# Cross-attention on one core: in the odd steps all dealt pieces stand between the first and the second pair

**Profiler page.** How to read it: one execution, slowest core, us unless ns; L and a number is a source line. 1 busy time by engine, 2 the same in 40 slices (tenths; PEclk the granted TensorE clock), 3 DMA queues, 4 the chain that set the end, 5 groups by cost and what they waited for, 6 DMA issues and landing times.

```text
span 411.0 us, 5471 instructions
## 1 busy us (share of the span) xinstructions
PE 397.1 (97%) x1868; PEld 162.0 (39%) x1868; DVE 270.3 (66%) x477; ACT 218.5 (53%) x434; POOL 84.0 (20%) x95
## 2 busy tenths in 40 slices
PE   6999999999999899999999999999999999998997
PEld 2444634333344433333444533334444433343324
DVE  6648655666675666667666666668667577877166
ACT  3110035755656646565656565574655577757640
POOL 9300200002220020503121011403210114414120
PEclk9999759999999989999999999999999999999999
DMA  7679980149247634348308864166119161012301
GB/s 219 234 161 240 248 235 1 58 110 180 76 128 139 166 94 109 110 124 166 97 9 153 181 164 126 63 153 136 36 27 160 63 165 26 22 29 60 93 3 65
DMA packets 33436, 47.57 MB, mean 116 GB/s; under 512 B 10560, under 2 KB 22080, under 8 KB 32640
## 3 DMA queue, kind: packets, MB, share of 16 engines
q1 hardware_dynamic: 28184, 42.92, 43.0%
q0 software_dynamic: 3168, 2.52, 2.5%
q10 hardware_dynamic: 2056, 1.77, 1.7%
HBM read 31.22 MB, written 13.30 MB: 108 GB/s over the span
## 4 chain that ended last, share of the span: by engine, by line
PE 86%; DVE 5%; ACT 3%; DMA 3%; issue 2%; SPq 0%; ACTq 0%; DVEq 0%
PE pv_bank L709 18%; PE st_bank L682 17%; PE work L595 8%; PE mx_bank L696 7%; PE work L585 7%; PE work L580 6%; PE work L640 6%; DVE mrow L965 3%; PE work L634 3%; PE work L590 3%; ACT P L862 2%; PE work L610 2%; DMA xT<-in_x_t_dram 2%; PE work L682 2%; DMA qst<-mT 1%
## 5 line engine op out<-in xcount | busy, mean ns | idle before, releaser
L965 DVE TENSOR_REDUCE mrow<-mx_bank 128x1 fp32r<-128x504 f32 x320 | 205.2, 674 | 102.1 <-PE mx_bank L696 101.5
L862 ACT ACTIVATE P<-st_bank 126x512 f32<-126x512 f32 x280 | 152.8, 596 | 106.9 <-PE st_bank L682 105.8
L696 PE MATMUL mx_bank<-kst,qst 48*128 48x504 f32 x320 | 124.7, 461 | 2.8 <-DVE mrow L965 2.2
L682 PE MATMUL st_bank<-qst,kst 49*126 49x512 f32 x280 | 104.3, 453 | 0.4 <-DMA qst<-mT 0.4
L709 PE MATMUL pv_bank<-P,vaug 126*32 126x512 f32 x640 | 80.4, 609 | 0.7 <-ACT P L862 0.6
L682 PEld LDWEIGHTS st_bank<-qst,kst 49*126 49x126 f32 x280 | 42.6, 186 | 86.6 <-ACT P L862 50.8
L696 PEld LDWEIGHTS mx_bank<-kst,qst 48*128 48x128 f32 x320 | 51.8, 188 | 16.2 <-DVE mrow L965 13.0
L595 PE MATMUL work<-wv,cT 128*126 128x320 f32 x128 | 42.7, 455 | 0.0
L1142 POOL DMA_DIRECT2D den_scratch<-denc x18 | 10.4, 579 | 151.9 <-DVE denc L984 151.9
L585 PE MATMUL work<-cT,wkd 128*128 128x512 f32 x64 | 32.0, 613 | 0.0
L709 PEld LDWEIGHTS pv_bank<-P,vaug 126*32 126x32 f32 x640 | 15.9, 110 | 35.8 <-issue 28.7
(11 more groups left out here) (102 smaller groups left out, 304.8 us busy)
## 6 DMA issues: line engine op xcount, KB each, us to landing
parts_scratch<-parts SPq DMA_DIRECT2D x15, 512.0 KB, 2.9
cT<-in_ctx_t_dram SPq DMA_DIRECT2D x4, 1024.0 KB, 7.3
qst<-parts_scratch SPq DMA_DIRECT2D x16, 256.0 KB, 5.4
kst<-parts_scratch SPq DMA_DIRECT2D x15, 252.0 KB, 7.6
qst<-parts_scratch SPq DMA_DIRECT2D x24, 128.0 KB, 4.7
kst<-parts_scratch SPq DMA_DIRECT2D x23, 126.0 KB, 7.2
xres<-in_x_dram SPq DMA_DIRECT2D x4, 640.0 KB, 5.6
out_dram<-ob SPq DMA_DIRECT2D x16, 160.0 KB, 1.8
```

Of the source, the lines that this page charges most:

```text
L682: nc.tensor.matmul(bank[0:KT, :], kst[at:at + SR + 1, h // 2, kt * KT:(kt + 1) * KT].bitcast(f32r), qst[at:at + SR + 1, h // 2, :].bitcast ...
L696: nc.tensor.matmul(mx_bank[j % 2][:, 0:T], qst[at:at + SR, h // 2, n * QT:(n + 1) * QT].bitcast(f32r), kst[at:at + SR, h // 2, :].bitcast( ...
L862: nc.scalar.activation(P[:, step % 3, j, :], bank[0:KT, :], ACT.Exp, scale=SCALE).then_inc(exp_done, 1)
L965: nc.vector.tensor_reduce(mrow[:, group % 2, at:at + 1].bitcast(f32r), mx_bank[j % 2][:, 0:T], axis=AX.X, op=ALU.max).then_inc(mx_read, 1)
```

**Starting point.**

| what | before |
|---|---|
| time, median of 3 | 412.95 us |
| profiled execution: its own time / its span | 412.84 us / 411.0 us |
| TensorE busy, of the span | 397.1 us (97%) |
| VectorE busy / ScalarE busy | 270.3 us (66%) / 218.5 us (53%) |
| `mrow` maximum, VectorE: count, mean | 320, 674 ns |
| exponential from `st_bank`, ScalarE: count, mean | 280, 596 ns |
| stretch 145 to 235 us: TensorE / VectorE / ScalarE busy | 89.38 / 60.22 / 52.19 us |
| granted TensorE clock in that stretch | 0.98 |

**Computes.**

```python
q = _split_heads(hidden_states @ w_q, HEADS)      # 4 x 512 x 320
k = _split_heads(text @ w_k, HEADS)               # 4 x 504 x 512 -> 320
v = _split_heads(text @ w_v, HEADS)
out_text = _merge_heads(_sdpa(q, k, v))           # scores / sqrt(16), softmax, times v
k_ip = _split_heads(ip_h @ w_k_ip, HEADS)
v_ip = _split_heads(ip_h @ w_v_ip, HEADS)
out_ip = _merge_heads(_sdpa(q, k_ip, v_ip, mask=mask_ip))
out = (out_text + out_ip) @ w_out + b_out + residual
```

**Change tried.** Where the pieces of the odd steps stand.

`early` is the number of a step's pieces that come between its first and its second pair. It was half of them, rounded up, in odd steps and in the first step of the first batch; now it is all of them. The second pair of such a step is then followed directly by the first pair of the next step. Even steps and the last batch are as before. In the three batches concerned, every odd step has two pieces or more, and so has the first step, so 31 steps change.

```diff
                         if first == 0:
                             before(b, s)
 
-                            early = (len(pieces[s]) + 1) // 2 if s % 2 == 1 or b + s == 0 else 0
+                            early = len(pieces[s]) if s % 2 == 1 or b + s == 0 else 0
                             if not has_next:
                                 early = 0
                             for which, c in pieces[s][:early]:
                                 piece(which, c, batch_of(which, b), b)
                     for which, c in pieces[s][early:]:
                         piece(which, c, batch_of(which, b), b)
```

**Estimate beforehand.** TensorE was taken to bound the kernel, busy 89.38 of 90 us from 145 to 235 us. 31 times 0.79 is 24.5 us, plus about 2 and about 1 us, less some 2 us, gives 438.5 us, between 431 and 445.

**After the run.** Change in run time: +6.7%.

The kernel after takes 439.54 us (median of 4 runs, 439.14 to 443.84) against 412.88 us before: a ratio of 1.0667, 95% interval 1.06 to 1.0734. That is 26.7 us more.

A forecast was written before the change was run, and what follows sets the result against it.

The forecast's parts named there:

- The main cause: Between two pairs with no piece between them: the maxima take the time the piece filled, 0.79 us lost each time.
- a bare row, two pairs with nothing between them, takes 2.32 us: In the last batch before the change: two pairs start at 328.68, the values' products follow at 331.00, 2.32 us.
- a row with one piece took 2.39 us: Before the change, two pairs with one piece of 0.86 us between them take from 148.19 to 150.58, 2.39 us.
- all 31 changed steps pay this: At every changed step 0.79 us is lost: 31 times 0.79 is 24.5 us, all on TensorE's path.
- a reciprocal and copies on VectorE lengthen some rows by 2 us in all: Between VectorE's maxima: a reciprocal of 0.24 us every fourth step, copies of values in some, about 2 us in all.
- the third projection waits 0.6 us longer for its bank in step 7: Step 7, two middle batches: the projection stands one pair earlier, waits about 0.6 us longer, about 1 us together.
- waits which stood behind short pieces would be absorbed: Waits that exist before the change behind short pieces are absorbed, some 2 us back.
- The other side: VectorE and ScalarE keep up, only 31 switches of 0.2 us fall away, 407 us; faster by over 0.2%: 3%.

**Why the prediction was right.**

The prediction was 438.5 us, between 431 and 445; the time is 439.54 us, against 412.88 before. The main cause is the one that it named: with no piece of work between two pairs of score products, TensorE waits for VectorE, and right behind it for ScalarE, to free the two banks of PSUM (the memory that TensorE writes its products to) that each of them reads, about 0.8 us at each of some 30 places. Putting one piece back between the pairs, at all of these places, took the kernel from 439.54 to 419.18 us; putting all the pieces behind both pairs, so that the two pairs of one step stand bare instead, gave 436.92 us.

- The step that a bare row, two pairs with nothing between them, takes 2.32 us, read from the last batch before the change: half of the rows measure 2.31 to 2.33 us. That batch has four banks for the transposed scores `st` and the others have two, but the scores for the maxima, `mx`, have two in both, and it is `mx` that ends the row. With the maxima over half their columns the row is 2.10 us, with the exponentials halved it stays at 2.32, and with both halved it is 1.79.
- The step that a row with one piece took 2.39 us, so that 2.32 + 0.86 - 2.39 = 0.79 us is lost at each place: the cycles of two steps whose row is of that length, and that hold no other new wait, grew by 0.77 to 0.86 us.
- The step that all 31 changed steps pay this: it holds for 29 of them. Up to the first values' products, which lie behind the changed steps 0 and 1 of the first batch, the kernel after is 0.6 us ahead, not 1.6 us behind. The sum of the other 29 cycles is 27.3 us, less 0.6 is the 26.7 us of the measurement.
- The step that a reciprocal and copies on VectorE lengthen some rows by 2 us in all was right in size: the rows with the reciprocal of 0.24 us between the maxima take 2.41 to 2.43 us, 0.1 us more at some 12 places. What the ordinary cycles grew by over 0.79 us adds up to 2.0 us; that the rest of it comes from copies is not shown.
- The step that the third projection waits 0.6 us longer for its bank in step 7 of the two middle batches: it waits 2.5 us in place of 1.2 over the two, so 0.65 us longer each. The price of about 1 us was too low all the same, as these two cycles grew by 1.77 us each, which is 2.0 us together over two ordinary ones.
- The step that waits which stood behind short pieces would be absorbed, some 2 us back, failed: only two of the 29 cycles grew by less than 0.77 us, by 0.68 and 0.50, which is 0.4 us back.
- A term that the prediction did not have is the clock at the border to the second batch. The cycle there grew by 1.62 us, 0.83 more than an ordinary one, with the granted clock at 0.50 (1.2 of 2.4 GHz) for 6.7 us in place of 3.3 us. Just ahead of it TensorE had stood idle for 1.51 us, until a transfer of the maxima landed, against 0.41 us before. But with one piece put back between the pairs the idle time there was 0.25 us and the low clock lasted as long, so that this wait is not shown to be the reason, and it stays open.

So the forecast of 25.5 us owes part of its closeness to luck. Of its terms, the start came out 2.2 us lower (0.6 us ahead in place of 1.6 behind), the absorbed waits gave back 1.6 us less, step 7 cost 1.0 us more, and the border 0.8 us. Together this is 1.2 us, the difference to 26.7 us.

The other side, that only the switches from a piece to a pair would fall away and 407 us come out, needed VectorE and ScalarE to keep up in a bare row. Even with half the work on both they did not: with the maxima and the exponentials over half their columns the change cost 12.6 us (410.36 against 397.77).

**What to carry to other kernels.**

An engine that is busy two thirds of the time can still hold up the one that bounds the kernel, if its work comes in bursts and only two banks stand between them: what counts is the time between two uses of a bank, here about 1 us that other work has to fill after each pair, not the mean share. Deal filler work so that every gap gets at least that much, by the length of the pieces and not by their number, and read the price of a bare row from a stretch of the kernel that already has one. The Trainium skill's "Perfetto Trace Analysis", section "Optimization Strategy", says that the same gap repeating on the engine that should be saturated can mean that there isn't enough SBUF or PSUM for the next tile; the trace of this kernel agrees, with 0.38 to 0.55 us of idle time ahead of `st` in 29 bare rows, on a PSUM whose eight banks are all given away. More banks at full work were not tried; with the maxima over half their columns, a row with four banks for `st` took 1.86 us and one with two took 2.10 us.

**What the runs showed of the hardware.**

The maximum over 504 columns of PSUM takes VectorE 674 ns and over 252 columns 412 ns; the exponential over 512 columns takes ScalarE 600 ns and over 256 columns 383 ns. So halving the columns took off only 39% and 36%, as a fixed part stays, by an estimate from the two lengths about 150 to 170 ns (412 - (674 - 412) = 150; 383 - (600 - 383) = 166).

The Trainium skill, "VectorE: DVE Perf Modes", section "The TRN2 errata — SBUF-src ops pay a fixed extra latency per instruction", gives 120 + columns cycles at 0.96 GHz for VectorE from PSUM. An estimate from that page is 650 ns and 388 ns: the difference per column agrees with the trace, and the measured times, 674 and 412 ns, stand 24 ns above at both lengths.

The early start of the kernel after was not foreseen. From 57.5 to 63 us the granted clock is 0.55 before and 0.99 after; at 0.50 in both traces (1.2 of 2.4 GHz) a pair takes 1.14 us and a projection's piece 1.85 to 2.0 us. Ahead of the rise the kernel after ran its two pieces of the first step in one stretch (3.71 us from 52.62 us on), where before a pair stood between them. The Trainium skill, "TensorE: Matmul & The Clock Gate", section "Part 1: The HAM clock gate", says that the clock is held down until activity releases it, and has two levels; the two levels are in these traces. The other runs leave open whether the order of the pieces brought the rise forward. With the two pieces apart it came at 58.5 us or later in all three traces, and with the two in one stretch at 54.1 to 57.6 us in four; but in a fifth with them in one stretch, that with the exponentials halved, the granted clock was 0.50 from 33.5 to 71.0 us.
